# Six-stage transformer step on one core: first moments of LayerNorm taken in the stage in front, and a reordered head of the 32-head attention

## What was changed

The tile of moments (`stats`) becomes one for all stages. The stage in front takes the moments of its successor's first tiles, between the instructions of its own VectorE tail: 6 tiles for the latent attention, 4 for the biased attention, 6 for the 32-head attention, 4 for the experts. The successor's VectorE starts with what is left: the aggregation, or the moments of the last tiles after the first tiles have been normalised.

In the 32-head attention the units 0 to 11 (three items) go round four banks, 0 to 3, rather than two; the first `scores_t`, which writes to banks 2 and 3, waits until the twelve maxima are taken. TensorE turns the second sequence right after the units of item 0, and the third after those of item 1; the first `max_transpose` and `scores_t` come later in its order, and ScalarE's copies, `high`, `middle`, `max_rows` and exponentials of the head change order with them. What is computed is the same.

```diff
--- before.py
+++ after.py
@@ -79,11 +79,22 @@
 
 
 
+FIRST_MOMENTS = {"mla": 6, "a1": 4, "cross": 6, "moe": 4}
+
+
+def next_moments(c, dve, x_done, count, tile):
+
+    moments = c.counter("ln_stats")
+    dve.wait_ge(x_done.sem, x_done.at(count))
+    dve.bn_stats(c.stats[:, tile, :], c.x[:, tile, :]).then_inc(moments.sem, 1)
+
+
 def permanent_buffers(c):
     nc = c.nc
     c.ps = c.ctx.enter_context(nc.psum_tensor("ps", [P, 8, BANK], F32))
     c.x = c.sbuf("x", [P, TT, DIM])
     c.xnT = c.sbuf("xnT", [P, DT, TOK])
+    c.stats = c.sbuf("stats", [P, TT, 6])
     c.ident = c.sbuf("ident", [P, P])
     c.identb = c.sbuf("identb", [P, P], BF16)
 
...
@@ -379,7 +390,7 @@
                 def statistics(half):
                     if first is not None:
                         dve.wait_ge(first.x_in[half].sem, 16)
-                    for t in range(half * HT, (half + 1) * HT):
+                    for t in range(max(half * HT, FIRST_MOMENTS["a1"] if first is None else 0), (half + 1) * HT):
                         dve.bn_stats(stats[:, t, :], c.x[:, t, :]).then_inc(stats_done.sem, 1)
                     for t in range(half * HT, (half + 1) * HT):
                         dve.wait_ge(stats_done.sem, stats_done.at(t + 1))
@@ -500,17 +511,23 @@
                 quotients(3)
                 outputs(N - 2)
                 residual(2)
+                next_moments(c, dve, x_done, 1, 0)
                 quotients(4)
                 residual(3)
+                next_moments(c, dve, x_done, 2, 1)
                 quotients(5)
                 outputs(N - 1)
                 residual(4)
                 quotients(6)
                 quotients(7)
+                next_moments(c, dve, x_done, 3, 2)
                 residual(5)
+                next_moments(c, dve, x_done, 4, 3)
                 if scales is not None:
                     scales.vector(dve)
+                next_moments(c, dve, x_done, 5, 4)
                 residual(6)
+                next_moments(c, dve, x_done, 6, 5)
                 residual(7)
                 dve.wait_ge(x_done.sem, x_done.at(TT))
 
...
@@ -1308,14 +1325,10 @@
                                       xp[:, 0, k % 2, half_cols(k // 2)].bitcast(F32), ALU.subtract)\
                         .then_inc(xp_lo.sem, 1)
 
-                for t in range(HT):
+                variance(0)
+                normalise(0)
+                for t in range(FIRST_MOMENTS["mla"], TT):
                     statistics(t)
-                variance(0)
-                statistics(HT)
-                statistics(HT + 1)
-                normalise(0)
-                statistics(HT + 2)
-                statistics(HT + 3)
                 variance(1)
                 fold_rest(0)
                 normalise(1)
...
@@ -2025,6 +2038,8 @@
                         rounded(t + 3)
                     if t == 1:
                         keys.low(dve)
+                    if t >= 4:
+                        next_moments(c, dve, x_done, t - 2, t - 4)
                 dve.wait_ge(x_done.sem, x_done.at(TT))
 
             @block.scalar
@@ -2270,6 +2285,7 @@
     MAXR = 8
     SCALE = 8.0 ** -0.5
     EARLY = 2
+    WIDE_RING = 12
     DENSE, DENSE_ROWS = TT - QT, GROUPS * (HD + 1)
     SLOTS = DENSE + 2 * QT
     WIDTH = (DIM,) * DENSE + (P,) * (2 * QT)
...
@@ -2331,6 +2347,8 @@
         def score_bank(n, u):
 
             i = 4 * n + u
+            if i < WIDE_RING:
+                return i % 4
             return i % 2 if n < LAG else (0, 1, 7)[(i - 4 * LAG) % 3]
 
         def max_bank(n):
@@ -2533,15 +2551,13 @@
                                       by_head(rec[:, s % 2, 0:heads], s).unsqueeze(last).broadcast_to(shape), ALU.mult)\
                         .then_inc(on_done.sem, 1)
 
-                moments(0, EARLY)
                 statistics(0)
                 inverse(0)
                 for t in range(EARLY):
                     normalised(t)
-                moments(EARLY, 5)
+                moments(FIRST_MOMENTS["cross"], TT)
+                statistics(1)
                 remainder(0)
-                moments(5, TT)
-                statistics(1)
                 inverse(1)
                 offsets()
                 maxima(0)
@@ -2557,6 +2573,8 @@
                 for n in range(N - LAG, N):
                     for s in LAST_SLOTS.get(n, ()):
                         quotients(s)
+                        if 2 <= s < 2 + FIRST_MOMENTS["moe"]:
+                            next_moments(c, dve, x_done, s - 1, s - 2)
                 for s in END_SLOTS:
                     quotients(s)
 
@@ -2611,18 +2629,18 @@
                 normalised(3)
                 normalised(4)
                 normalised(5)
-                max_rows(0)
                 high(1)
                 normalised(6)
                 normalised(7)
+                max_rows(0)
                 middle(1)
+                high(2)
                 max_rows(1)
+                middle(2)
                 exponentials(0, 0)
-                high(2)
-                middle(2)
                 max_rows(2)
+                high(3)
                 exponentials(0, 1)
-                high(3)
                 middle(3)
                 max_rows(3)
                 for n in range(N - 1):
@@ -2657,8 +2675,10 @@
                         pe.wait_ge(mt_done.sem, mt_done.at(TLAG))
                     elif i > 4 * LAG + 2:
                         pe.wait_ge(mx_done.sem, mx_done.at(i - 2))
-                    elif i > 1:
+                    elif i >= WIDE_RING + 2:
                         pe.wait_ge(mx_done.sem, mx_done.at(i - 1))
+                    elif i > 3:
+                        pe.wait_ge(mx_done.sem, mx_done.at(i - 3))
 
                 def score(n, u, qt):
                     b, g = place(n)
@@ -2690,6 +2710,8 @@
                         pe.wait_ge(exp_done.sem, exp_done.at(2 * n - 1 + kt))
                     elif kt:
                         pe.wait_ge(rest_done.sem, rest_done.at(2))
+                    else:
+                        pe.wait_ge(mx_done.sem, mx_done.at(WIDE_RING))
 
                 def score_t(n, kt, h):
                     b, g = place(n)
@@ -2755,26 +2777,22 @@
                 turn(0)
                 for u in range(4):
                     scores(0, u)
-                scores(1, 0)
-                scores(1, 1)
+                turn(1)
+                for u in range(4):
+                    scores(1, u)
+                turn(2)
                 max_transpose(0)
-                turn(1)
-                scores(1, 2)
-                scores(1, 3)
-                scores(2, 0)
-                scores(2, 1)
+                for u in range(4):
+                    scores(2, u)
                 max_transpose(1)
-                scores_t(0, 0)
-                turn(2)
-                scores(2, 2)
-                scores(2, 3)
                 scores(3, 0)
                 scores(3, 1)
-                max_transpose(2)
-                scores_t(0, 1)
+                scores_t(0, 0)
                 turn(3)
                 scores(3, 2)
                 scores(3, 3)
+                max_transpose(2)
+                scores_t(0, 1)
                 scores(4, 0)
                 scores(4, 1)
                 max_transpose(3)
...
@@ -3028,7 +3046,6 @@
                                           xp[:, 0, dt, cols(half)].bitcast(F32), ALU.subtract).then_inc(x_lo.sem, 1)
 
                 dve.sem_inc(m3.sem, 2)
-                statistics(0)
                 variances(0)
                 statistics(1)
                 normalised(0)
```

More of the change, by code:

```diff
@@ L202, in sb @@
             return tmp.enter_context(nc.sbuf_tensor(f"{name}_{n}", shape, dt))
-        stats, mv = sb("stats", [P, TT, 6]), sb("mv", [P, TT, 2])
+        stats, mv = c.stats, sb("mv", [P, TT, 2])
         std, rstd = sb("std", [P, TT]), sb("rstd", [P, TT])
```

## The program it belongs to

```python
x = x + L0_attn(layernorm(x))             # 16 heads of 16, low-rank updates on the weights
x = x + L0_xattn(layernorm(x), ctx_512)   # latent attention, 16 heads of 128
x = x + L0_ffn(layernorm(x))              # quantised feed-forward
x = x + L1_attn(layernorm(x))             # 16 heads of 16, causal, with a linear bias
x = x + L1_xattn(layernorm(x), ctx_512, ctx_512)
x = x + L1_ffn(layernorm(x))              # 8 experts, top 2, and a shared one

def _L1_xattn_ref(q, k, v):
    QH, KVH = (32, 8)
    D = E // QH                           # 8
    G = QH // KVH
    qh = q.reshape(b, s, KVH, G, D).transpose(0, 2, 3, 1, 4)
    kh = k.reshape(b, s, KVH, D).transpose(0, 2, 1, 3)
    vh = v.reshape(b, s, KVH, D).transpose(0, 2, 1, 3)
    scores = jnp.einsum('bkgsd,bktd->bkgst', qh, kh) * (1.0 / jnp.sqrt(jnp.float32(D)))
    attn = jax.nn.softmax(scores, axis=-1) / DROPOUT
    out = jnp.einsum('bkgst,bktd->bkgsd', attn, vh)
```

## Baseline

| | |
|---|---|
| median of 3 runs | 785.28 us (784.26 to 786.69) |
| the profiled execution's own time, its span | 787.35 us, 785.2 us |
| TensorE busy, weight loads | 691.0 us (88%), 450.2 us |
| VectorE, ScalarE, GpSimd busy | 557.8 us (71%), 432.4 us (55%), 193.5 us |
| TensorE's granted clock, mean | 0.939 |
| start of latent attention, of the biased attention | about 110.2, 459.3 us |
| start of the 32-head attention, of the experts | about 563.6, 685.8 us |
| `bn_stats` of one tile | 0.41 us |

### Profiler output for the unedited kernel

How to read it: one execution, slowest core, us unless ns; L and a number is a source line. 1 busy time by engine, 2 the same in 40 slices (tenths; PEclk the granted TensorE clock), 3 DMA queues, 4 the chain that set the end, 5 groups by cost and what they waited for, 6 DMA issues and landing times. The chain is left out here.

```text
span 785.2 us, 13291 instructions
## 1 busy us (share of the span) xinstructions
PE 691.0 (88%) x4766; PEld 450.2 (57%) x4778; DVE 557.8 (71%) x1087; ACT 432.4 (55%) x896; POOL 193.5 (25%) x295
## 2 busy tenths in 40 slices
PE   5999989999999999999857569999678888789997
PEld 3555567566666756666433445666423444378886
DVE  5578678686868777686669954565658889465665
ACT  4557743635536273553649755455357899633222
POOL 2413001303032130303224315130032111352450
PEclk9999998999999999999979779999957999959999
DMA  4725432202112120210142106230020334303201
GB/s 124 194 63 163 142 93 61 75 20 69 46 43 51 52 76 14 76 44 8 28 116 36 63 21 182 63 83 3 5 57 18 79 72 106 111 2 109 76 32 54
DMA packets 55698, 53.59 MB, mean 68 GB/s; under 512 B 15526, under 2 KB 46310, under 8 KB 55526
## 3 DMA queue, kind: packets, MB, share of 16 engines
q1 hardware_dynamic: 54718, 52.27, 24.3%
q10 hardware_dynamic: 916, 0.47, 0.2%
HBM read 26.84 MB, written 2.04 MB: 37 GB/s over the span
## 5 line engine op out<-in xcount | busy, mean ns | idle before, releaser
L428 DVE TENSOR_REDUCE a_nm<-ps 128x2 f32<-128x512 f32 (+1 forms) x112 | 75.3, 687 | 28.4 <-PE ps L724 18.1
L2518 DVE TENSOR_REDUCE x_nm<-ps 128x2 f32<-128x512 f32 x128 | 79.9, 683 | 16.1 <-PE ps L2665 13.2
L1534 PE MATMUL ps<-m_xp,m_mp 128*128 128x512 f32 x288 | 77.1, 405 | 0.2 <-DVE m_wr L1237 0.2
L2601 ACT ACTIVATE x_pt<-ps 128x1024 f32<-128x1024 f32 x64 | 63.9, 1023 | 9.2 <-PE ps L2696 9.1
L1409 ACT ACTIVATE m_junk<-ps,m_nm 128x256 bf16<-128x256 f32 x128 | 58.6, 483 | 12.5 <-DVE m_nm L1254 12.5
L1201 POOL TENSOR_SCALAR fw<-fw,finv 128x256 f32<-128x256 f32 x24 | 11.6, 482 | 212.4 <-PE ps L1613 212.4
L2665 PE MATMUL ps<-kx,a_qs 48*128 48x256 bf16 x256 | 46.1, 303 | 19.5 <-DVE x_nm L2518 10.9
L1534 PEld LDWEIGHTS ps<-m_xp,m_mp 128*128 128x128 f32 x288 | 52.1, 193 | 14.5 <-issue 4.7
L3117 PE MATMUL ps<-x_xp,x_wp 128*128 128x512 f32 x216 | 55.5, 408 | 0.0
L1217 DVE TENSOR_TENSOR m_qcs<-ps,mw_tab 64x512 f32<-64x512 f32 x64 | 44.1, 688 | 7.6 <-PE ps L1534 6.1
L1224 DVE TENSOR_TENSOR m_qcs<-ps,mw_tab 128x512 f32<-128x512 f32 x64 | 41.1, 684 | 7.5 <-PE ps L1534 7.2
(11 more groups left out here) (305 smaller groups left out, 1650.1 us busy)
## 6 DMA issues: line engine op xcount, KB each, us to landing
a_qs<-a_parts SPq DMA_DIRECT2D x48, 128.0 KB
a_ks<-a_parts SPq DMA_DIRECT2D x48, 128.0 KB
m_q<-m_qs SPq DMA_DIRECT2D x32, 128.0 KB
x_gb<-scr_g SPq DMA_DIRECT2D x8, 512.0 KB, 3.7
fw<-in_f_w SPq DMA_DIRECT2D x12, 256.0 KB
a_qs<-a_ks SPq DMA_DIRECT2D x46, 64.0 KB
mw_wq<-in_m_wq SPq DMA_DIRECT2D x8, 256.0 KB, 2.8
mw_wo<-in_m_wo SPq DMA_DIRECT2D x8, 256.0 KB, 2.7
```

The lines of the kernel that those rows point to most:

```text
L428: dve.tensor_reduce(dst, src, AX.X, ALU.max, negate=True).then_inc(mx_done.sem, 1)
L1534: mm = pe.matmul(c.ps[:, QB_BANKS[k], :], mp[:, p % 2, w, dt, tile * P:(tile + 1) * P], xp[:, x, dt, half_cols(half)], start=((dt, w, x) = ...
L2518: dve.tensor_reduce(nm[:, n % ITEMS, QT * u:QT * u + QT], c.ps[:, score_bank(n, u), :].rearrange("p (t k) -> p t k", t=QT), AX.X, ALU.max, ...
L2601: act.activation(pt[:, n % 2, kt, :], c.ps[:, 2 + 2 * kt:4 + 2 * kt, :].rearrange("p b n -> p (b n)"), ACT.Exp, scale=SCALE).then_inc(exp_ ...
```

## Forecast, written ahead of the run

The 32-head attention's head, with TensorE at half clock taking over as limit, and VectorE's moments at later stage starts were the bounds. Gains 3.0 + 1.0 + 1.0 + 0.4 = 5.4 us: 785.3 to 779.9 us, range 776.5 to 783.2 us.

## On the chip

New time over old: 0.9951, so close to no change.

The kernel after takes 781.52 us, the median of 5 runs (779.87 to 783.27), against 785.28 us (784.26 to 786.69). The ratio is 0.9951, with a 95% interval of 0.9930 to 0.9971, so the change makes it faster by 2.3 to 5.5 us (3.8 us by the medians).

A forecast was written before the change was run, and what follows sets the result against it.

The forecast's parts named there:

- The wait that four banks take away: Head of the 32-head attention: TensorE runs ahead until it is the limit; 3.3 us of about 5 us idle time won.
- Six aggregations make the first remainder 0.3 us late: Head of the 32-head attention: the first queries' low part goes out about 0.3 us later; net gain there 3.0 us.
- The biased attention, forecast as 1.0 us: Its start: 1.41 us of moments leave, the last tile's 0.41 us stands behind the last residual in front; 1.0 us won.
- The experts, forecast as 1.0 us: Start of the experts: 1.41 us of moments leave, 1.0 us counted as won after a slightly longer tail in front.
- The latent attention, forecast as 0.4 us: Its start: a 1.28 us table load begins with the stage and must end before the root, leaving 0.4 us won.
- The strongest way to the other side: Loop of the 32-head attention: clock rise delayed by six items loses 8.4 us, giving 788.3 us; chance of slower 0.04.

## Review

### Why the prediction was right in the time, and where its steps missed

The forecast was 779.9 us, 776.5 to 783.2 us, and the measured median is 781.52 us against 785.28 us: faster, by 0.49% (0.29% to 0.70%). The size was overestimated by 1.6 us, and four of its terms were mis-sized, two too high and two too low, so that the errors in part cancelled. That much is luck.

**The main cause is the head of the 32-head attention.** With that part of the change alone the kernel took 781.75 us against 784.20 us (ratio 0.9969, 0.9953 to 0.9985), and the time from the stage's table load to the first matmul of its loop fell from 29.15 to 26.50 us. With the score units going round four banks and the sequences turned earlier, TensorE can run ahead of VectorE's maxima there, and VectorE's idle time between the first and the twenty-first fell from 5.4 to 2.8 us. With only the moments moved to the stages in front the ratio was 0.9978 (0.9965 to 0.9990). Together that is 0.53%, beside 0.49% for the full change.

**The wait that four banks take away: right, and mis-sized.** The prediction counted 3.3 us of 5 us idle time as won, since TensorE, at half clock and busy 4.60 of 5 us, would take over as the limit. It did: in the new head it is busy 5.00 and 4.88 of 5 us in the first ten. But the gain is 2.7 us. What is left stands mostly at the fourth item, where VectorE is idle for 0.98 and 1.14 us. TensorE spends 581.6 to 583.6 us on the first `scores_t` and the turning of the fourth sequence, between the second and the third unit of that item. And the last remainder waits for ScalarE's high part, which stands behind a copy of turned maxima that itself waits 1.29 us for TensorE, and behind the issue of a DMA (0.62 us). The stretch that the prediction gave to twenty maxima holds 22; its 5 us of idle time, counted apart from that, was right. Four banks are worth 1.9 us of the 2.7 us and the new order 0.8 us: with the new order on two banks the same stretch took 28.73 us, since TensorE then waits for maxima within four units and begins the next turning 0.7 us later. The orders of TensorE and of ScalarE were not tried apart. These parts rest on one profile each, but the stretch repeats well: 29.54 and 29.57 us in two profiles with the old order, 26.42 to 26.85 us in four with the new one.

**"Six aggregations make the first remainder 0.3 us late": wrong cause.** The remainder did come 0.33 us later after the table load, 4.07 us instead of 3.74 us. But with the same order there, in a kernel with the whole change and two bias copies of the biased attention moved besides, it came at 3.74 us, and in a second profile of the unchanged kernel, with no aggregation there, at 4.08 us; the first score, too, came 9.80 us after the load there, against 9.75 us with the change. What goes with it is the clock of the four transposes ahead: 1.11 us at a granted clock of 0.50, 0.78 us at 1.00. The aggregations fit into a wait for ScalarE. The change owes no 0.3 us here.

**The biased attention, forecast as 1.0 us: nothing.** This is the step that failed most. The first tiles are turned 1.6 us earlier, 1.2 us of it won at this place, but the first projection comes 7.39 us after the last residual of the stage in front, where it was 7.42 us (7.26 and 7.29 us in two other profiles with the moments in their old place). ScalarE's copies of the turned tiles stand behind two copies of a bias, and these wait for a DMA that lands some 3.0 us after its issue. ScalarE's wait for it grew from 0.77 to 1.93 us, by all that had been won. The trace of before showed it: the bias copies at 464.22 us with `DMA a_bo` as what they had waited for, and the copies of the turned tiles right behind. The forecast followed the chain from the moments to the turning and stopped one engine short. With those bias copies moved behind the turned tiles the projection came after 5.66 us, and the kernel took 778.74 us against 784.87 us (ratio 0.9920, 0.9890 to 0.9950).

**The experts, forecast as 1.0 us: 1.3 us.** From the table load to the first turned tile it was 3.90 us and is 2.59 us. The four moments of 1.41 us leave entirely but for 0.1 us, and in front the tail is not longer (4.1 us from the turning of the last output tiles to the table load, before and after): VectorE had idle time between the quotients, and the moments went there. The root now starts at 681.19 us, right behind the stage's table load, and is done at 681.39 us; but the reciprocal stands behind the moments of the last four tiles until 681.83 us. Some 0.4 us more lie there; no run tried it.

**The latent attention, forecast as 0.4 us: 0.94 us.** The table load does set the root, as forecast: the root starts at 111.39 us, right behind the load that took 1.28 us, where it was 112.14 us. The Trainium skill, in "ScalarE: Activation LUTs", section "What ACT_TABLE_LOAD costs", has 1283 ns for the load whatever the table; the trace agrees, with 1.28 us. So the root is 0.66 us earlier, counted from the stage's load. The rest was overlooked: before, two more moments (0.74 us) stood between the first variances and the reciprocal, which ended up waiting for them and not for the root.

**The strongest way to the other side did not come.** The loop was to be entered at half clock, with a late rise costing up to 8.4 us. It is entered at half clock, in every profile, and the rise comes 5.6 us after the entry with the change, 4.9 us and 6.3 us in two profiles of the kernel before. Over all eight profiles it is 3.9 to 6.3 us: an earlier start takes the rise along. The price was also put too high. It set 3.8 us for an item at half clock against 2.4 us, but at full clock an item of the loop takes 2.60 us in every profile, so six items would have cost 7.2 us, not 8.4 us.

Summed by profile, the change is worth 2.7 + 0 + 1.3 + 0.94 = 4.9 us, inside the 2.3 to 5.5 us of the timed runs. The median has 3.8 us. Of the 1.1 us between the two, 0.16 us are given back in the tail of the biased attention: from its last exponential to the next table load it takes 9.59 us in all five profiles with early moments, and 9.42 or 9.43 us in the three without. Whether the rest is given back somewhere can't be told: executions of one kernel differ by 3 to 5 us.

### What to carry to other kernels

A gain at the head of a stage has to be followed to the first instruction that the stage can't do without, over every engine's queue: here 1.2 us of it vanished behind an unrelated DMA that an in-order engine waited for. A ring of banks is worth sizing by what the producer makes between two interruptions of another kind: here that is four units, and two banks left TensorE waiting exactly when it had a turning to do next. And where two profiles differ by twice what the medians do, compare them item by item, the waits for DMAs as well as the granted clock, before the difference is given to the change. A stretch at half clock can stand behind a stall that cost more than it did.

### What the runs showed of the hardware

- The same four 128x128 fp32 transposes, at the same place, took 0.78 us or 1.11 us, as the granted clock was 1.00 or 0.50. The unchanged kernel had either in its two profiles. A third of a microsecond at one landmark, in a single profile, is no evidence for a cause in the order of instructions.
- The half-clock stretch around the head of the 32-head attention lasted 27.3, 30.7 or 34.1 us in eight profiles, and the clock rose 3.9 to 6.3 us after the loop was entered.
- For one DMA in the loop of the 32-head attention TensorE waited 1.91 us in two profiles, and 0.44 to 0.76 us in the six others. In one of the two 3.4 us at half clock followed and in the other none; the item took 5.71 us and 4.58 us, against 3.10 to 3.43 us in the six.
- In the experts' first 25 us the profile of before spent 20.5 us at half clock and that of after 13.7 us, and this left little mark on the end. With the moments in their old place the stage takes 99.42 and 99.25 us with 20.5 us at half clock, and 99.12 us with 13.7 us. With early moments it takes 97.85 us with 13.7 us, and 97.38 us with the new order on two banks, where 17.1 us were at half clock.
